# Query projection through flagged weights, rows turned block by block, and a shorter idle stretch at the end, in an eight-core transformer stack

## The chip, the cores and the metric

The kernel runs on the eight cores of one Trainium2 chip, without any exchange between them. Each core has TensorE (PE), VectorE (DVE), ScalarE (ACT), GpSimd (POOL) and SyncE (SP), which runs the DMA queue here. The metric is device microseconds of the slowest core. The kernel before took 230.34 us, the median of three runs (229.94, 230.34 and 258.28).

## The reference

Two sequences of 1024 tokens with 128 features pass four residual steps, each behind a layer norm. All of it is float32.

```
x = x + attn_a(layernorm(x))   # 16 heads of 64, band of +-16 tokens, relative positions
x = x + ffn(layernorm(x))
x = x + attn_b(layernorm(x))
x = x + ffn(layernorm(x))      # the same weights again

ffn(x):     x_prev = x moved by one token
            xr = mu_r*x + (1-mu_r)*x_prev;  xk = mu_k*x + (1-mu_k)*x_prev
            out = sigmoid(xr @ W_r.T) * (square(relu(xk @ W_k.T)) @ W_v.T)

attn_b(x):  q, k, v = split(x @ w_qkv + b_qkv), 16 heads of 8
            q = elu(q) + 1;  k = elu(k) + 1
            out = sum_j (rope(q)_i . rope(k)_j) / (q_i . k_j) * v_j,  then @ w_out + b_out
```

## The kernel before

Four cores share one sequence. Each computes attn_a, the first FFN and the keys and values of attn_b for all 1024 tokens, but the queries of attn_b, its output and the last FFN for its own 256 tokens and the one before them (257 columns, `NQ`). Which quarter is its own comes as data: `mine` is a table of four flags, one of them 1. The program is the same on all cores, so the kernel picks its quarter by multiplying with the flags. The order of each engine is written out by hand, with semaphores between engines; there is no scheduler.

**Stages.** attn_a works in two chunks of 512 tokens (`c` = 0, 1) and eight pairs of heads (`p`). The softmax is spread over DVE, POOL and ACT; its last GpSimd step is `norm` (L457). `weigh_values` (L711) and `values_out` (L721) follow on PE. The results leave PSUM through ACT (`evac_even`, L1077) and DVE (`evac_odd`, L1356).

**Units.** The first FFN and the keys and values of attn_b run in three units of four, two and two blocks of 128 tokens (units 0, 1 and 2). For a unit DVE takes statistics and normalises its blocks one by one (`normalise`, L1392: `norm_first` ahead of the FFN, `norm_mid` ahead of attn_b). PE turns them (`turn_in` L730, `turn_mid` L770), and ACT copies them out of PSUM (`turned` L1090, `turned_mid` L1120; the latter fills `x3`, all tokens of the attn_b input with features on the partitions). Before the change the last block's normalisation alone signals, and PE waits for it ahead of its first transpose. `gate_key_mixed` (L750, L754) multiplies with the gate and key weights of the FFN, `value` (L762) with its value weights, `project` (L780) with the key and value weights of attn_b. DVE then does `square_relu` (L1431, L1433), `log_sigmoid` (L1418), `add_bias` (L1451, L1453), `gate` (L1424, L1426), `elu_one` (L1463) and `value_bias` (L1458). GpSimd rotates the keys (`rotation`, L468 to L474) and multiplies keys with values (`features`, L481).

**Queries.** `select_queries` (L1470, L1473) on DVE sums the four quarters of `x3`, each times its flag, into `x3q`, 257 columns: three quarters when units 0 and 1 are turned, the last when unit 2 is. `project_queries` (L794) multiplies `x3q` with two weights, the query weights and the same with the columns swapped in pairs (for the rotation). DVE adds the bias and forms elu + 1 in three steps (L1547 twice, L1550; ACT's exponential L1198 between), and masks it (L1552). ACT takes the swapped half (L1202).

**Quotients.** 32 steps: `den` (L921) gives four denominators, ACT inverts three of them (logarithm L1207, exponential L1212), DVE one (L1557), and `z` (L960) multiplies with the features.

**The end.** `last_outputs` (L941) completes the core's own 384 rows (three blocks, the first for its last row only) in PSUM banks 3 to 5, DVE takes statistics and normalises (L1581), PE turns (L993), ACT copies (L1243) and scales the single column of the token before the own ones with `has_prev` (L1244), and the second FFN follows (L1001, L1004, L1009).

**Idle products.** `stay_warm` (L592) puts bf16 products of 512 columns, whose result nobody reads, where PE would wait. Their numbers stand in `WARM_TAIL` and `WARM_END`.

Of the kernel before, what the change touches and what calls it, by code (L numbers as in the profile page):

```python
# [58 lines left out]
WARM_TAIL = (6, 2, 12, 4, 3)  # L59
WARM_DEN = (3, 3)  # L60
WARM_END = (2, 14, 3, 3)
# [95 lines left out]
def program(nc, ins, out_dram, xn_dram, rel_dram, rotated_dram):  # L157
    ctx = ExitStack()
    with ctx:
# [94 lines left out]
        r_buf = arena[:].rearrange("p (k h t) -> p k h t", k=BLK, h=ROWG)  # L254
        sm_flat = sm[:].rearrange("p a k w h -> p (a k w h)")
# [61 lines left out]
        x4_ps, out_stored = sems("x4_ps out_stored")  # L317
# [103 lines left out]
        def _(pool):  # L421
# [120 lines left out]
            for c in range(NC):  # L542
# [10 lines left out]
                if c == 0:  # L553
# [7 lines left out]
                    g.memset(idle_late, 0.0).then_inc(idle_zeroed, 1)  # L561
            rotation(0)
# [23 lines left out]
        def _(pe):  # L586
# [139 lines left out]
            def turn_in(u):  # L726
                first, n, at, _ = unit_rows(u)
                t.wait_ge(f_xh, u + 1)
                for k in range(n):
                    mm = t.transpose(ps[:, UNIT_BANKS[u][0], k * P:(k + 1) * P], xh[:, at.start + k, :], ident[:])  # L730
                mm.then_inc(f_tps, 1)
# [33 lines left out]
            def turn_mid(u):  # L765
                first, n, at, _ = unit_rows(u)
                t.wait_ge(b_xh, u + 1)
                t.wait_ge(f_ls, u + 1)
                for k in range(n):
                    mm = t.transpose(ps[:, UNIT_BANKS[u][0], k * P:(k + 1) * P], xh[:, at.start + k, :], ident[:])  # L770
                mm.then_inc(b_tps, 1)
# [19 lines left out]
            def project_queries():  # L791
                t.wait_ge(x3_sel, QUARTERS)
                for k, w in enumerate((R["wqkv"][:, 0:E], R["wq_swap"])):
                    t.matmul(ps[:, k, 0:NQ], w, x3q, start=True, stop=True).then_inc(qp_ps, 1)  # L794
# [105 lines left out]
            value(2)  # L900
            stay_warm(idle_late, WARM_TAIL[2], 4)
# [3 lines left out]
            project_queries()  # L905
# [63 lines left out]
            t.wait_ge(mq_first, 1)  # L969
            den(0)  # L970
            stay_warm(idle_late, WARM_DEN[0], DVE_BANKS[1])
            den(1)
            t.wait_ge(qp_swap, 1)
# [17 lines left out]
            t.wait_ge(f_xh, LAST)  # L991
            for k in range(QSEL):
                mm = t.transpose(ps[:, 1, k * P:(k + 1) * P], xh4[:, k, :], ident[:])  # L993
            mm.then_inc(f_tps, 1)
# [18 lines left out]
        def _(act):  # L1013
# [188 lines left out]
            a.activation(q_elu[:, 1, :], ps[:, 1, 0:NQ], ACT.Identity, bias=R["bq"][:, 1:2]).then_inc(qp_swap, 1)  # L1202
# [39 lines left out]
            a.wait_ge(f_tps, LAST)  # L1242
            a.copy(fx4[:, P:], ps[:, 1, P:QSEL * P]).then_inc(f_tev, 1)  # L1243
            a.activation(fx4[:, P - 1:P], ps[:, 1, P - 1:P], ACT.Copy, scale=R["has_prev"]).then_inc(f_tev, 1)  # L1244
# [11 lines left out]
        def _(dve):  # L1256
# [130 lines left out]
            def normalise(u, src, mv_s, rstd_s, xh_s):  # L1387
# [3 lines left out]
                for k in range(n):  # L1391
                    ins_ = d.tensor_scalar(xh[:, at.start + k, :], src(k), mv[:, first + k, 0:1], rstd[:, first + k:first + k + 1],  # L1392
                                           ALU.subtract, ALU.mult)
                ins_.then_inc(xh_s, 1)
# [70 lines left out]
            def select_queries(quarter):  # L1465

                mine = R["mine"][:, quarter:quarter + 1]
                src = x3[:, quarter * OWN:quarter * OWN + NQ]
                if quarter == 0:
                    d.tensor_scalar(x3q, src, mine, None, ALU.mult).then_inc(x3_sel, 1)  # L1470
                else:
                    d.wait_ge(x3_sel, quarter)
                    d.scalar_tensor_tensor(x3q, src, mine, x3q, ALU.mult, ALU.add).then_inc(x3_sel, 1)  # L1473

# [56 lines left out]
            d.wait_ge(b_tev, 2)  # L1531
            for quarter in range(QUARTERS - 1):
                select_queries(quarter)
# [5 lines left out]
            elu_one(1)  # L1539
            value_bias(1)  # L1540
# [68 lines left out]
```

## Time and profile before

| | |
|---|---|
| time, median of three runs | 230.34 us |
| the profiled execution's own time | 232.59 us |
| its span, slowest core (core 1) | 230.8 us |
| spans of the other seven cores | 227.3 to 228.9 us |
| busy, PE / DVE / ACT / POOL | 216.9 / 156.0 / 134.7 / 102.1 us |
| chain that ended last | PE 64%, ACT 16%, DVE 8%, POOL 3%, DMA 3%, issue 3% |

The page of the profile describes one execution on its slowest core. A chain row gives the start, the duration and what ran, merged over equal instructions in a row; "issue" is time in which the engine waited for nothing that the profile shows. A float32 product is two instructions on PE in the timeline, except for a transpose. Busy PE includes the idle products.

### The profile page before, as it was taken

How to read it: one execution, taken by the hardware profiler on the slowest of the kernel's cores; microseconds unless marked ns; L12 is line 12 of the kernel's file. 1: busy time of each engine (PE TensorE's matmuls, PEld its weight loads, DVE VectorE, ACT ScalarE, POOL GpSimd, SP SyncE). 2: the span in 40 equal slices, each digit the busy share in tenths (PEclk: the TensorE clock that was granted, in tenths of full speed). 3: DMA queues.
4: the chain of work that ended last, by engine and by line, in shares of the span. 5: the costliest groups of instructions: out<-in, count | busy, mean ns of one | idle time of the engine just before them, and what ended most of it. 6: DMA issues, size and time to landing. Idle time of an engine off the chain costs nothing.

```text
span 230.8 us, 5043 instructions; the slowest of 8 cores (227.3 to 230.8 us)
## 1 busy us (share of the span) xinstructions
PE 216.9 (94%) x2020; PEld 146.5 (63%) x2020; DVE 156.0 (68%) x270; ACT 134.7 (58%) x228; POOL 102.1 (44%) x130
## 2 busy tenths in 40 slices
PE   7979999699999999999989997988999999999993
PEld 3565567477799976676889995753444444444752
DVE  5672679766341158889853636969999898998433
ACT  2415577636731129998752242428999798898212
POOL 4102149948539305464700820084999996020000
PEclk9999999889999999999999999999999999999998
DMA  6959599915599100000000000000050000000000
GB/s 121 265 180 235 123 275 319 183 27 186 110 221 196 31 0 3 0 3 0 4 0 3 0 3 0 1 0 3 23 161 25 0 4 0 3 0 0 3 0 23
DMA packets 12694, 15.77 MB, mean 68 GB/s; under 512 B 864, under 2 KB 9600, under 8 KB 12288
## 3 DMA queue, kind: packets, MB, share of 16 engines
q1 hardware_dynamic: 12672, 15.46, 27.5%
q8 instruction: 16, 0.26, 0.5%
q14 instruction: 6, 0.05, 0.1%
HBM read 12.49 MB, written 2.97 MB: 67 GB/s over the span
## 4 chain that ended last, share of the span: by engine, by line
PE 64%; ACT 16%; DVE 8%; POOL 3%; DMA 3%; issue 3%; SPq 1%; DVEq 0%; ACTq 0%
PE ps L721 13%; PE ps L711 7%; PE ps L960 6%; ACT arena L1207 6%; PE ps L658 6%; ACT arena L1212 6%; PE ps L654 6%; PE ps L921 5%; PE ps L675 5%; DMA x_tok<-in_x 3%; PE ps L623 3%; PE ps L689 3%; PE ps L592 2%; PE ps L967 2%; ACT kt L1056 1%
## 5 line engine op out<-in xcount | busy, mean ns | idle before, releaser
L1557 DVE RECIPROCAL arena<-ps 128x257 f32<-128x257 f32 x32 | 54.5, 1753 | 4.0 <-PE ps L921 4.0
L960 PE MATMUL ps<-arena,pt 128*64 128x257 f32 x256 | 34.6, 392 | 0.0
L452 POOL TENSOR_TENSOR sm<-sm,mx 128x512 f32<-128x512 f32 x16 | 16.7, 1044 | 32.3 <-DVE mx L1343 32.2
L721 PE MATMUL ps<-wvo,arena 128*128 128x128 f32 x256 | 30.6, 277 | 0.0
L721 PEld LDWEIGHTS ps<-wvo,arena 128*128 128x128 f32 x256 | 29.4, 192 | 0.7
L1207 ACT ACTIVATE arena<-ps 128x771 f32<-128x771 f32 x32 | 26.0, 813 | 5.3 <-PE ps L921 5.3
L1212 ACT ACTIVATE arena<-arena 128x771 f32<-128x771 f32 x32 | 27.1, 846 | 0.8
L960 PEld LDWEIGHTS ps<-arena,pt 128*64 128x64 f32 x256 | 15.6, 136 | 15.0 <-issue 9.7
L921 PE MATMUL ps<-xw,kbuf 32*128 32x257 f32 x256 | 22.9, 427 | 1.5 <-ACT arena L1207 1.4
L447 POOL TENSOR_TENSOR rm<-rm,mask 128x512 f32<-128x512 f32 x12 | 13.5, 1148 | 22.2 <-DMA rm<-relative 22.2
L1356 DVE COPY arena<-ps 128x512 f32<-128x512 f32 x16 | 10.9, 686 | 18.0 <-PE ps L711 18.0
L921 PEld LDWEIGHTS ps<-xw,kbuf 32*128 32x128 f32 x256 | 10.0, 183 | 14.0 <-ACT arena L1207 10.7
L711 PE MATMUL ps<-pt,xw 64*128 64x128 f32 x256 | 17.7, 282 | 1.0 <-ACT pt L1067 0.7
L658 PEld LDWEIGHTS ps<-xT,band 128*128 128x128 f32 x64 | 11.7, 190 | 10.6 <-issue 4.5
L654 PE MATMUL ps<-xT,band 128*128 128x512 f32 x32 | 17.5, 628 | 0.8 <-ACT xT L1038 0.8
L481 POOL TENSOR_TENSOR pt<-late 128x512 f32<-128x512 f32 (+2 forms) x24 | 17.8, 772 | 0.5 <-POOL late L474 0.2
L658 PE MATMUL ps<-xT,band 128*128 128x272 f32 x64 | 17.7, 399 | 0.1
L711 PEld LDWEIGHTS ps<-pt,xw 64*128 64x128 f32 x256 | 15.4, 187 | 3.3 <-issue 1.7
L1077 ACT COPY arena<-ps 128x512 f32<-128x512 f32 x16 | 9.4, 586 | 12.5 <-PE ps L711 12.5
L468 POOL TENSOR_TENSOR late<-kbuf,rest_in 128x256 f32<-128x256 f32 (+1 forms) x3 | 2.7, 907 | 27.7 <-DVE kbuf L1463 27.7
L1339 DVE TENSOR_TENSOR sm<-ps,rm 128x512 f32<-128x512 f32 x16 | 10.8, 678 | 6.1 <-PE ps L675 6.1
L1056 ACT COPY kt<-ps 64x544 f32<-64x544 f32 x22 | 13.3, 606 | 2.4 <-PE ps L658 2.1
(192 smaller groups left out, 362.2 us busy)
## 6 DMA issues: line engine op xcount, KB each, us to landing
rm<-relative SPq DMA_DIRECT2D x12, 256.0 KB, 7.0
xw<-normalised SPq DMA_DIRECT2D x4, 512.0 KB, 10.6
relative<-fbuf SPq DMA_DIRECT2D x6, 264.0 KB, 2.6
rest_in<-in_rest SPq DMA_DIRECT2D x1, 1543.5 KB, 15.0
band<-in_band SPq DMA_DIRECT2D x1, 1028.0 KB, 9.7
xw<-rotated SPq DMA_DIRECT2D x8, 128.5 KB, 2.6
rm<-relative SPq DMA_DIRECT2D x8, 128.0 KB, 3.6
arena<-in_value SPq DMA_DIRECT2D x1, 1024.0 KB, 11.0
```

Source lines behind the costliest of these rows:

```text
L452: g.tensor_tensor(sm[:, n % 2], sm[:, n % 2], over_window, ALU.subtract).then_inc(sub_done, 1)
L481: ins_ = g.tensor_tensor(wf[:, quad % 2, r, first:first + n], rk[:, first:first + n, at].unsqueeze(3).broadcast_to([P, n, DB, DB]), v_tok[ ...
L654: t.matmul(ps[:, 0, :], wq[:, p * P:(p + 1) * P], xT[:, HALO + c * CH:HALO + (c + 1) * CH], start=True, stop=True).then_inc(q_ps, 1)
L658: mm = t.matmul(ps[:, 1 + k, 0:KH], wk[:, p * P:(p + 1) * P], xT[:, c * CH + k * KH:c * CH + (k + 1) * KH], start=True, stop=True)
L711: mm = t.matmul(ps[:, STEP_BANKS[c][v % 2] + par, w * P:(w + 1) * P].rearrange("p (g t) -> p g t", t=SUB), xwin[rows, c, win, :], pt[rows, ...
L721: mm = t.matmul(ps[:, Y_BANKS[c * 2 + k // 2], (k % 2) * P:(k % 2 + 1) * P], zh[:, h, k * P:(k + 1) * P], wvo[:, h, :], start=(h == 0), st ...
L921: mm = t.matmul(ps[:, bank, 0:NQ], kT[rows, jb * P:(jb + 1) * P], mq[rows, quad, :], start=True, stop=True)
L960: mm = t.matmul(ps[h * D:(h + 1) * D, Z_BANKS[pair], 0:NQ], wf[:, quad % 2, r, jb].rearrange("p a d -> p (a d)"), r_buf[:, jb, r, :], star ...
L1056: ins_ = a.copy(kt_bufs[buf][rows, par, :].rearrange("p (a t) -> p a t", a=2), ps[rows, 1:3, 0:KH])
L1207: a.activation(r_buf[:, jb, 0:ACT_ROWS, :], ps[:, ACT_BANK:ACT_BANK + ACT_ROWS, 0:NQ], ACT.Ln).then_inc(ln_done, 1)
L1212: a.activation(v, v, ACT.Exp, scale=-1.0).then_inc(r_act, 1)
L1557: d.reciprocal(r_buf[:, s % BLK, ACT_ROWS, :], ps[:, DVE_BANKS[s % 2], 0:NQ]).then_inc(r_dve, 1)
```

## The change

Five things are changed.

1. The flags go into the weights. GpSimd multiplies the two query weights with each of the four flags (eight products of 128x128, kept in `own_w` over the space of `rm`, whose last reader is the last score addition). PE multiplies all four quarters of `x3` with the flagged weights and adds them up in PSUM, in banks 5 and 6. Three quarters stand behind `value(2)`, the last behind `turn_mid(2)`. `select_queries` and `x3q` are gone. `WARM_TAIL` goes from 12 to 0 idle products in the first of these places and from 4 to 2 in the second.
2. `normalise` signals after each block, and PE waits for each block ahead of its own transpose.
3. DVE does `norm_mid(2)` ahead of `value_bias(1)`.
4. As bank 6 is now also one of the denominators' banks, the wait for the swapped query stands ahead of `den(0)`; it stood behind `den(1)`.
5. At the end nine idle products stand ahead of the transposes instead of 16, and two behind them instead of three. The first block is turned into bank 3, the others into bank 1, and ACT scales the single column ahead of its copy.

How the rows of DVE (VectorE) stand between the relu of unit 2 and the query's bias, before (`qt` holds `x3q`, `late` the value bias's result, `L1392` is `norm_mid`):

```order
L1392 TENSOR_SCALAR fbuf<-x_tok,mv,rstd 128x128 x2
L1470 TENSOR_SCALAR qt<-x,rest_in 128x257
L1473 SCALAR_TENSOR_TENSOR qt<-x,rest_in,qt 128x257 x2
L1431 TENSOR_SCALAR fbuf<-ps 128x256
...
L1463 SCALAR_TENSOR_TENSOR kbuf<-kbuf 128x256
L1458 TENSOR_TENSOR late<-ps,rest_in 128x256
L1392 TENSOR_SCALAR fbuf<-x_tok,mv,rstd 128x128 x2
L1473 SCALAR_TENSOR_TENSOR qt<-x,rest_in,qt 128x257
L1547 TENSOR_SCALAR sm<-ps,rest_in 128x257
```

and now:

```order
L1409 TENSOR_SCALAR fbuf<-x_tok,mv,rstd 128x128 x2
L1447 TENSOR_SCALAR fbuf<-ps 128x256
...
L1479 SCALAR_TENSOR_TENSOR kbuf<-kbuf 128x256
L1409 TENSOR_SCALAR fbuf<-x_tok,mv,rstd 128x128 x2
L1474 TENSOR_TENSOR late<-ps,rest_in 128x256
L1547 TENSOR_SCALAR sm<-ps,rest_in 128x257
```

The four rows on `qt` are gone, and the norm stands ahead of the value bias.

PE (TensorE) behind `project(1)`, before (`mask` marks idle products, `kbuf` the key transposes, `qt` the query products):

```order
L762 MATMUL ps<-rest_in,fbuf 128x128 x2
L592 MATMUL ps<-mask 128x512 x12
L788 MATMUL ps<-ident,kbuf 128x128 x2
L770 MATMUL ps<-ident,fbuf 128x128 x2
L592 MATMUL ps<-mask 128x512 x4
L794 MATMUL ps<-qt,rest_in 128x257 x2
```

and now (`rm` holds `own_w`):

```order
L770 MATMUL ps<-rest_in,fbuf 128x128 x2
L802 MATMUL ps<-x,rm 128x257 x6
L796 MATMUL ps<-ident,kbuf 128x128 x2
L778 MATMUL ps<-ident,fbuf 128x128 x2
L600 MATMUL ps<-mask 128x512 x2
L802 MATMUL ps<-x,rm 128x257 x2
```

Six query products stand where the 12 idle ones were, and the last two follow the last transposes.

POOL (GpSimd) now, from the new products to the second rotation; before, the list was the same without its first row:

```order
L568 TENSOR_SCALAR rm<-rest_in 128x128 x8
L471 TENSOR_TENSOR late<-kbuf,rest_in 128x512
L473 TENSOR_TENSOR late<-kbuf,rest_in 128x256 x2
L477 TENSOR_TENSOR late<-late 128x512
L484 TENSOR_TENSOR pt<-late 128x256 x4
L471 TENSOR_TENSOR late<-kbuf,rest_in 128x256
```

The eight products stand between the last softmax step and the first rotation. The diff, without unchanged surroundings:

```diff
-WARM_TAIL = (6, 2, 12, 4, 3)
+WARM_TAIL = (6, 2, 0, 2, 3)
+QUERY_BANKS = (5, 6)
-WARM_END = (2, 14, 3, 3)
+WARM_END = (2, 7, 2, 3)
...
+        own_w = rm[:].rearrange("p k a w h -> p (k a w h)")[:, 0:QUARTERS * 2 * E].rearrange("p (i a e) -> p i a e", i=QUARTERS, a=2)
...
-        x4_ps, out_stored = sems("x4_ps out_stored")
+        x4_ps, out_stored, own_w_done = sems("x4_ps out_stored own_w_done")
...
+            g.wait_ge(s_added, NC * NP_)
+            for quarter in range(QUARTERS):
+                for k, w in enumerate((R["wqkv"][:, 0:E], R["wq_swap"])):
+                    ins_ = g.tensor_scalar(own_w[:, quarter, k], w, R["mine"][:, quarter:quarter + 1], None, ALU.mult)
+            ins_.then_inc(own_w_done, 1)
...
             def turn_in(u):
-                t.wait_ge(f_xh, u + 1)
                 for k in range(n):
+                    t.wait_ge(f_xh, first + k + 1)
...
             def turn_mid(u):
-                t.wait_ge(b_xh, u + 1)
                 for k in range(n):
+                    t.wait_ge(b_xh, first + k + 1)
...
-            def project_queries():
-                t.wait_ge(x3_sel, QUARTERS)
-                for k, w in enumerate((R["wqkv"][:, 0:E], R["wq_swap"])):
-                    t.matmul(ps[:, k, 0:NQ], w, x3q, start=True, stop=True).then_inc(qp_ps, 1)
+            def project_queries(quarter):
+                for k in range(2):
+                    mm = t.matmul(ps[:, QUERY_BANKS[k], 0:NQ], own_w[:, quarter, k, :], x3[:, quarter * OWN:quarter * OWN + NQ],
+                                  start=(quarter == 0), stop=(quarter == QUARTERS - 1))
+                    if quarter == QUARTERS - 1:
+                        mm.then_inc(qp_ps, 1)
...
+            t.wait_ge(own_w_done, 1)
+            for quarter in range(QUARTERS - 1):
+                project_queries(quarter)
-            project_queries()
+            t.wait_ge(b_tev, len(UNITS))
+            project_queries(QUARTERS - 1)
...
+            t.wait_ge(qp_swap, 1)
-            t.wait_ge(qp_swap, 1)
...
-            t.wait_ge(f_xh, LAST)
             for k in range(QSEL):
-                mm = t.transpose(ps[:, 1, k * P:(k + 1) * P], xh4[:, k, :], ident[:])
-            mm.then_inc(f_tps, 1)
+                t.wait_ge(f_xh, BLK + k + 1)
+                mm = t.transpose(ps[:, 1 if k else OUT_BANK, k * P:(k + 1) * P], xh4[:, k, :], ident[:])
+                if k != 1:
+                    mm.then_inc(f_tps, 1)
...
-            a.activation(q_elu[:, 1, :], ps[:, 1, 0:NQ], ACT.Identity, bias=R["bq"][:, 1:2]).then_inc(qp_swap, 1)
+            a.activation(q_elu[:, 1, :], ps[:, QUERY_BANKS[1], 0:NQ], ACT.Identity, bias=R["bq"][:, 1:2]).then_inc(qp_swap, 1)
             def log(s):
...
+            a.activation(fx4[:, P - 1:P], ps[:, OUT_BANK, P - 1:P], ACT.Copy, scale=R["has_prev"]).then_inc(f_tev, 1)
+            a.wait_ge(f_tps, LAST + 1)
-            a.activation(fx4[:, P - 1:P], ps[:, 1, P - 1:P], ACT.Copy, scale=R["has_prev"]).then_inc(f_tev, 1)
...
                 for k in range(n):
-                    ins_ = d.tensor_scalar(xh[:, at.start + k, :], src(k), mv[:, first + k, 0:1], rstd[:, first + k:first + k + 1],
-                                           ALU.subtract, ALU.mult)
-                ins_.then_inc(xh_s, 1)
+                    d.tensor_scalar(xh[:, at.start + k, :], src(k), mv[:, first + k, 0:1], rstd[:, first + k:first + k + 1],
+                                    ALU.subtract, ALU.mult).then_inc(xh_s, 1)
             def norm_first(u):
...
-            def select_queries(quarter):
-                mine = R["mine"][:, quarter:quarter + 1]
-                src = x3[:, quarter * OWN:quarter * OWN + NQ]
-                if quarter == 0:
-                    d.tensor_scalar(x3q, src, mine, None, ALU.mult).then_inc(x3_sel, 1)
-                else:
-                    d.wait_ge(x3_sel, quarter)
-                    d.scalar_tensor_tensor(x3q, src, mine, x3q, ALU.mult, ALU.add).then_inc(x3_sel, 1)
...
-            d.wait_ge(b_tev, 2)
-            for quarter in range(QUARTERS - 1):
-                select_queries(quarter)
+            norm_mid(2)
-            norm_mid(2)
-            d.wait_ge(b_tev, 3)
-            select_queries(QUARTERS - 1)
-                d.tensor_scalar(dst[:, 0, :], ps[:, 0, 0:NQ], R["bq"][:, 0:1], 0.0, ALU.add, bound).then_inc(signal, 1)
+                d.tensor_scalar(dst[:, 0, :], ps[:, QUERY_BANKS[0], 0:NQ], R["bq"][:, 0:1], 0.0, ALU.add, bound).then_inc(signal, 1)
...
             for k in range(QSEL):
-                ins_ = d.tensor_scalar(xh4[:, k, :], x4[:, k, :], mv[:, k, 0:1], rstd[:, k:k + 1], ALU.subtract, ALU.mult)
-            ins_.then_inc(f_xh, 1)
+                d.tensor_scalar(xh4[:, k, :], x4[:, k, :], mv[:, k, 0:1], rstd[:, k:k + 1], ALU.subtract, ALU.mult).then_inc(f_xh, 1)
```

## Rows read from the trace of the kernel before

**Rows 1.** The head of the profile's page: span of the core shown and range of all cores.
```profile
span 230.8 us, 5043 instructions; the slowest of 8 cores (227.3 to 230.8 us)
```
**Rows 2.** Windows of core 1: stretch, length, busy per engine, granted PE clock, DMA share, GB/s.
```profile
46.00:49.00 3.00, 3.00 (x31) 2.33 (x23) 2.15 (x4) 0.49 (x2) 1.08 (x2) 0.64 0.27 60
```
**Rows 3.** Chain of waits, 138 to 158 us: start, duration, what ran.
```profile
145.91 0.43 DVE fbuf L1431
...
151.15 0.45 PE ps L770 x2
...
151.62 0.38 ACT x L1120
...
152.03 0.55 DVE qt L1473
...
152.62 0.71 PE ps L794 x2
...
154.41 0.44 DVE pr L1550
```
**Rows 4.** Timeline of PE, 136 to 160 us: start, duration, instructions, idle time before.
```profile
144.84 1.03 PE L754 MATMUL ps<-fx,mixed_w 128*128 128x256 f32 x4
...
147.47 2.75 PE L592 MATMUL ps<-mask 128*128 128x512 bf16 x12
```
**Rows 5.** Timelines of DVE and ACT, 136 to 160 us.
```profile
150.13 0.96 DVE L1392 TENSOR_SCALAR fbuf<-x_tok,mv,rstd 128x128 f32<-128x128 f32 x2
...
149.79 0.20 ACT L1085 ACTIVATE rstd<-lnv 128x2 f32<-128x2 f32 x1
```
**Rows 6.** Timeline of POOL, 136 to 160 us.
```profile
149.82 0.72 POOL L468 TENSOR_TENSOR late<-kbuf,rest_in 128x256 f32<-128x256 f32 x1 [15.79 <-DVE kbuf L1463]
150.50 0.98 POOL L470 TENSOR_TENSOR late<-kbuf,rest_in 128x128 f32<-128x128 f32 x2
...
152.43 1.50 POOL L481 TENSOR_TENSOR pt<-late 128x128 f32<-128x128 f32 x4
```
**Rows 7.** Timelines of DVE and POOL, norm blocks beside feature products at 131 us.
```profile
131.80 1.14 DVE L1392 TENSOR_SCALAR fbuf<-fbuf,mv,rstd 128x128 f32<-128x128 f32 x2
...
131.65 2.38 POOL L481 TENSOR_TENSOR pt<-late 128x256 f32<-128x256 f32 x4 [0.17 <-POOL late L474]
```
**Rows 8.** Timelines of DVE and POOL, a sum with two SBUF inputs at 103 us.
```profile
103.16 1.23 DVE L1426 TENSOR_TENSOR x_tok<-fbuf 128x512 f32<-128x512 f32 x1
...
102.81 1.04 POOL L457 TENSOR_TENSOR x<-x,rtot 128x512 f32<-128x512 f32 x1
```
**Rows 9.** Line 438 (min/median/max ns), then timelines of POOL, DVE and PE, 116 to 128 us.
```profile
L438 POOL TENSOR_SCALAR mixed_w<-rest_in x2: 602/604/606, 56.1 to 57.2; 128x128 f32<-128x128 f32 x2
...
127.27 1.27 POOL L468 TENSOR_TENSOR late<-kbuf,rest_in 128x512 f32<-128x512 f32 x1 [11.90 <-DVE kbuf L1463]
...
116.15 1.10 DVE L1392 TENSOR_SCALAR fbuf<-x_tok,mv,rstd 128x128 f32<-128x128 f32 x4
117.97 0.69 DVE L1356 COPY arena<-ps 128x512 f32<-128x512 f32 x1 [0.71 <-PE ps L711]
...
119.23 3.74 PE L721 MATMUL ps<-wvo,arena 128*128 128x128 f32 x32
```
**Rows 10.** The end: three chain rows, then timelines of DVE and ACT.
```profile
219.49 3.45 PE ps L592 x16
222.94 0.33 PE ps L993 x3
...
223.92 1.14 PE ps L1001 x8
...
221.24 1.05 DVE L1581 TENSOR_SCALAR fbuf<-ps,mv,rstd 128x128 f32<-128x128 f32 x3 [0.67 <-ACT rstd L1240]
...
223.31 0.37 ACT L1243 COPY fbuf<-ps 128x256 f32<-128x256 f32 x1 [2.17 <-PE ps L993]
223.58 0.27 ACT L1244 ACTIVATE fbuf<-ps,rest_in 128x1 f32<-128x1 f32 x1
```

## The prediction

> **What bounds the kernel now.** I read four views in this order. First the page's head and the granted clock: the profiled span is that of one core that is 230.8 us long while the shortest is 227.3 [rows 1]. That core ran at 0.64 of the full TensorE clock in a stretch in the middle [rows 2], in code that the change leaves alone. The execution took 232.59 us, of which 230.8 are span and 1.8 lie around it. It stands 2.25 above the median of 230.34; without that core's loss the others would put it near the median. So I take differences from this trace and subtract them from the median.
>
> Second, the chain of waits. Up to 140 us it runs through TensorE's value products, which follow each other without a gap (32 passes in 3.74 from 119.23 [rows 9]), so nothing can be won there, only lost. Between 140 and 156 us comes the passage of the last two token blocks (unit 2) through gate, second norm and query projection: short operations that hand over to each other [rows 3]. Then follow the 32 quotient steps, where ScalarE and TensorE take turns; whatever the passage gives or costs is handed on through them, as the same work starts earlier. Last comes the closing FFN, again a chain of single operations [rows 10].
>
> Third, the timelines of TensorE, VectorE and ScalarE inside the passage, to see who is late at each hand-over [rows 4, 5]; and GpSimd's, because it runs beside VectorE [rows 6 to 9].
>
> **The three early selections are worth nothing.** They go from VectorE: 1.4 us, ending where the relu of unit 2 starts at 145.91 [rows 3]. But that relu also needs TensorE's key products, which end at 144.84 + 1.03 = 145.87 [rows 4]. With the selections gone VectorE waits for TensorE instead and saves 0.04 at most.
>
> **Turning block by block.** Two turned blocks take 0.45 behind the normalisation [rows 3], three in a row behind other products 0.33 [rows 10], so one more costs 0.11 and one alone 0.34. When the first block is turned while the second is normalised, 0.11 is won. Before the gate products of unit 2 this moves everything of TensorE forward by 0.11, the relu too (145.80). VectorE is then busy without a gap until the second norm, so 0.11 is carried on. At the second norm of unit 2 the same 0.11 comes once more. In the units before, the transposes stand in a full TensorE queue: nothing.
>
> **The second norm ahead of the value bias.** Its scale is ready when ScalarE ends at 149.99 [rows 5], now 149.88; the norm could start some 0.04 earlier still. That does not help, for the norm is held by GpSimd. Its two blocks take 0.96 here [rows 5], against 1.10 for four when GpSimd is idle [rows 9]. GpSimd's first rotation product ends at 149.82 + 0.72 = 150.54, the second at 150.99 [rows 6]; the last norm block ends at 151.09, 0.1 behind. The rotation starts on VectorE's preceding result and so moves by 0.11 as well. The norm ends at 150.98: 0.11 won, none for the reordering (at most 0.08 more, if it slips in ahead).
>
> **The last selection.** From there: 0.05 to TensorE, 0.34 for the last block, 0.02 and ScalarE's copy of 0.38, 0.05 to TensorE: the last quarter of the queries starts at 151.82. Before it was 152.62, behind a selection of 0.55 with its hand-overs [rows 3]. **Won by here: 0.80.** The work taken over by the weights is on TensorE: three quarters more, two products each, two passes per product, 12 passes. The keys' four passes of 256 columns took 1.03 [rows 4], 0.26 each with the last one's own latency in it, so 12 take 3.1 at most; by the idle products, whose 512 columns pass in 3.45 / 16 = 0.22 [rows 10], 2.6. They stand where 12 idle products of 2.75 us stood, from 147.47 [rows 4], now 147.36. They end between 150.0 and 150.5, the two key transposes 0.22 later; the norm's last block comes at 150.98: at least 0.2 of cover. The final pair of query products is the old pair with the old 0.71 to its first signal.
>
> **A new collision.** VectorE's sum of the query's two halves has two inputs in SBUF. It started at 154.41 [rows 3], with GpSimd's feature products over at 152.43 + 1.50 = 153.93 [rows 6]. Now it would start at 153.61, while those products end at 153.82, moved by only 0.11. At 103.16 a product of this kind took 1.23 and ended 0.54 after GpSimd's end at 103.85 [rows 8]; 0.54 for 512 columns is 0.27 for 257. The sum ends at 154.09 and not 154.04: 0.05 lost (bounds 0 and 0.21). The Trainium skill (SBUF — State Buffer, Who interferes with whom) says that VectorE instructions with two SBUF inputs contend with GpSimd's reads; by that rule too the 0.05 is lost, and the trace agrees with its 1.23. The wait for the swapped query ahead of the first denominator costs nothing: ScalarE's copy ends 0.6 before the masked query does. Head: 0.75.
>
> **The eight multiplications on GpSimd.** Each is 0.60 [rows 9], 4.8 us in all. Before the first rotation, at 127.27, GpSimd is idle for 11.90 [rows 9]; that idle time starts at 115.37 with the end of the last softmax product, so they run to 120.2 and delay nothing of GpSimd's own. But the norm of unit 0, four blocks in 1.10 at 116.15 (same rows), now lies beside them. At 131.80 two such blocks took 1.14 beside feature products without a pause between them, 2.38 for four [rows 7]: one block gets through at each end of a GpSimd instruction. So the four blocks end at the ends 116.57, 117.17, 117.77 and 118.37, the last near 118.45 and not 117.25. The PSUM copy behind it, 0.69, then ends at 119.14 (it ended at 118.66), and TensorE reads its result at 119.23 [rows 9]. The cover is 0.1 thick. I cost it at nothing; bounds 0 and 0.1 by these rows, and far more if they mislead (below).
>
> **The end.** Sixteen idle products run from 219.49 to 222.94, though the norm's three blocks are ready at 221.24 + 1.05 = 222.29 [rows 10]. Nine end at 221.43. Two blocks are now turned before the third is ready, in a bank of its own for the single column, whose scaling (0.27) falls before 222.4, off the path. Third block: 222.29 + 0.05 + 0.34 = 222.68; copy, 0.02 + 0.37: 223.07; TensorE at 223.12 in place of 223.92. **Won: 0.80.** Two idle products of 0.22 in place of three end before that. Bounds: 0.65 (the idle products alone) and 0.80. All behind is unchanged.
>
> **Sum.** 0.75 + 0.80 = 1.55. The profiled time of 232.59 would become 231.0 with the same clock loss; the median of 230.34 becomes **228.8**. 2%, about what a measurement of this kernel can tell from no change, would be 4.6 us.
>
> **Rivals.**
> - TensorE becomes the bound of the passage. The first two query passes took 0.71, with their weights loaded behind a wait [rows 3]. If all 12 new passes cost 0.36, they end at 147.36 + 4.3 = 151.66, and four transposes (0.67) behind them at 152.33 instead of 151.37: the head's gain is gone and 0.2 more, 228.8 + 0.96 = 229.75. Against it: the keys' passes change weights each time too and took 0.26 at most. Chance 0.08.
> - Slower than before: GpSimd's eight multiplications hold VectorE's norm of unit 0 until the burst is over. The norm then ends at 120.2 + 1.1 = 121.3, the copy at 122.0, and TensorE's value products start 2.75 late: 228.8 + 2.75 = 231.55. It decides as soon as the norm ends later than about 120.1; there the gains are used up. Against it stand rows 7, where the second block did not wait for the third and fourth GpSimd product. Chance 0.06. The Trainium skill (same page and section) states that the order of issue decides who blocks; were the whole burst to count as issued first, this rival's time would follow, and rows 7 show the two taking turns instead.
> - One core loses clock in the middle, as in [rows 2], in most of the timed executions: 228.8 + 2.25 = 231.05. The profiled execution looks so, the runs of 229.94 and 230.34 cannot. Chance 0.07.
> - The head's gain is swallowed by the quotient loop, because something with a fixed start (GpSimd's features, the stored queries) decides there; only the end remains: 229.55. The chain names neither. Chance 0.06.
> - The forecast: 0.70. Others 0.03.
>
> **Numbers.** Two undisturbed runs differ by 0.4 (229.94 and 230.34), so the forecast alone, with the unsure terms of its sum (0.1 up, 0.35 down), spans about 228.2 to 229.5. With the rivals that swallow the head's gain and the spread around them the range is 227.9 to 230.1. Over 2% faster needs three times the sum: 0.03. Over 2% slower needs 4.6 us, more than any rival gives: 0.03. Within: 0.94.
>
> **What would show it.** Profile after: the relu of unit 2 released by TensorE and not following VectorE's own work; the second norm's two blocks again near 0.5 each, ending with GpSimd's rotation products; the last query pair directly behind ScalarE's copy; the norm of unit 0 stretched from 1.1 to some 2.3 us, with TensorE's value products behind it still unbroken; in the closing FFN 0.83 us from the norm's end on VectorE to the first gate product, where it was 1.63. It is wrong if TensorE shows a gap near 119, if turn passes are still waited for by the norm, or if the granted clock drops in the thinner stretch before the closing gate products.

## The result and the profile after

The changed kernel takes **229.16 us**, the median of 20 runs (lowest 228.14), beside 230.92 for the kernel before in as many runs on the same chip (lowest 229.68). The ratio is 0.9919, with a 95% interval of 0.9898 to 0.9941: 1.87 us won, 1.4 to 2.4. The medians are taken over all runs; the ratio leaves out four runs of 250 us and more (three before, one after), in which the chip was in a slower state (in the one after, the granted clock of its slowest core was 0.819). Forecast were 228.8 us and a gain of 1.55. Of the 0.36 by which the time lies above the forecast none is a smaller gain: the median of three from which it was counted was 230.34, and that of twenty is 230.92.

The head of the page and two of the eight cores of the profiled execution (230.1 us in all, of which the page shows the span) answer to [rows 1]:

```profile
span 228.3 us, 5026 instructions; the slowest of 8 cores (225.7 to 228.3 us)
```

```profile
core 3: 225.7 us, clock 1.000
...
core 5: 228.3 us, clock 0.998
```

Again one core is longer than the rest, 2.6 us longer than the shortest. Such a distance would drown every term of the forecast, so I first looked for where it arises. I cut every core's execution into stages at instructions of the chain: the last first-residual sum of unit 2 (L1389 after), the first denominator product (L936), the end of `last_outputs` (L956), the first product of the closing FFN (L1017), the last DVE operation. The stages behind the first cut agree on all eight cores within 0.01 us. The stage ahead of it lasts 137.3 us on core 7 and 139.9 on core 5, and that is the whole difference between these two cores. The slowest core is thus the one with the longest way to the first cut, and a time of the slowest core carries that with it. Against core 7, core 5 is 0.8 us late by 13 us and loses the other 1.8 between 43 and 49 us, the stretch of [rows 2]. There PE stands still for 1.40 us from 44.10, in the middle of its score products. The granted clock is 1.00 there, so this is not the loss of [rows 2], and the profile does not show what PE waited for. The edits below are read from the stages.

| stage, us | before | after | gain |
|---|---|---|---|
| values: from attn_b's norm of unit 0 to the cut | 24.67 | 24.61 | 0.06 |
| passage: from there to the first denominator product | 14.55 | 13.76 | 0.79 |
| quotient loop | 64.13 | 64.13 | 0 |
| last outputs to the first product of the closing FFN | 4.41 | 3.65 | 0.76 |
| from there to the last DVE operation | 4.70 | 4.70 | 0 |
| sum of the gains | | | 1.61 |

The stages give 1.61, inside the 1.4 to 2.4 of the timed runs.

The chain of waits of core 5 of the kernel after, through the passage (start, duration, what ran), against [rows 3]:

```profile
143.97 0.88 PE ps L762 x4
144.85 0.02 issue
144.87 0.44 DVE fbuf L1447
...
149.09 0.97 DVE fbuf L1409 x2
150.07 0.04 issue
150.11 0.33 PE ps L778
150.44 0.43 PE ps L600 x2
...
150.90 0.71 PE ps L802 x2
...
152.69 0.49 DVE pr L1550
...
153.20 0.39 DVE xw L1552
```

The relu (L1447) now stands 0.02 behind the key products of PE, which released it. Behind the second norm one transpose of 0.33 stands where two took 0.45, and between it and the last query pair (L802) lies ACT's copy alone; the chain goes through the two idle products (L600, 0.43) that PE passes beside it. The selection with its 0.55 and its hand-overs is gone.

GpSimd in the same stretch answers to [rows 6] (timeline: start, duration, instructions, idle time before):

```profile
148.78 0.72 POOL L471 TENSOR_TENSOR late<-kbuf,rest_in 128x256 f32<-128x256 f32 x1 [15.61 <-DVE kbuf L1479]
149.46 0.99 POOL L473 TENSOR_TENSOR late<-kbuf,rest_in 128x128 f32<-128x128 f32 x2
150.53 0.72 POOL L477 TENSOR_TENSOR late<-late 128x256 f32<-128x256 f32 x1
151.39 1.50 POOL L484 TENSOR_TENSOR pt<-late 128x128 f32<-128x128 f32 x4
```

The first rotation product ends at 149.50; the norm's first block, started at 149.09, ended at 149.59. Its second ended at 150.06, 0.1 behind the second rotation product. The query's sum starts at 152.69, 0.2 before the feature products end at 152.89, as forecast.

The end, in the chain of the same core, against [rows 10]:

```profile
219.51 0.42 DVE fbuf L1581
...
219.98 0.96 PE ps L1008 x3
220.95 0.43 PE ps L600 x2
...
221.41 1.16 PE ps L1017 x8
```

DVE's norm runs from 219.51 for 1.05 us to 220.56, and the first product starts 0.85 behind it. In [rows 10] it started 1.63 behind. The chain goes through the first norm block only, since PE starts to turn at 219.98 and the chain then stays on PE.

### The profile page after: what moved, and what is told of

Read it like the earlier page. It is cut to its first block, busy times and chain, and to the rows that moved or that the text cites. A ratio compares the mean times of both kernels' runs of the same rounds, so it can differ in the third digit from the quotient of the medians.

```text
span 228.3 us, 5026 instructions; the slowest of 8 cores (225.7 to 228.3 us)
## 1 busy us (share of the span) xinstructions
PE 213.6 (94%) x2010; PEld 145.2 (64%) x2010; DVE 154.2 (68%) x266; ACT 134.7 (59%) x228; POOL 106.8 (47%) x138
## 4 chain that ended last, share of the span: by engine, by line
PE 64%; ACT 17%; DVE 7%; POOL 4%; issue 3%; DMA 3%; SPq 1%; DVEq 0%; ACTq 0%
PE ps L729 13%; PE ps L719 7%; PE ps L975 6%; ACT arena L1223 6%; PE ps L666 6%; ACT arena L1228 6%; PE ps L662 6%; PE ps L936 5%; PE ps L683 5%; PE ps L631 3%; DMA x_tok<-in_x 3%; PE ps L697 3%; PE ps L982 2%; ACT kt L1072 1%; POOL sm L455 1%
## 5 line engine op out<-in xcount | busy, mean ns | idle before, releaser
L936 PE MATMUL ps<-xw,kbuf 32*128 32x257 f32 x256 | 22.9, 427 | 1.5 <-ACT arena L1223 1.4
L936 PEld LDWEIGHTS ps<-xw,kbuf 32*128 32x128 f32 x256 | 10.0, 183 | 14.0 <-ACT arena L1223 10.7
L683 PE MATMUL ps<-kt,qt 128*32 128x128 f32 x384 | 13.4, 276 | 1.4 <-issue 1.4
```

What stands on the lines that cost most here:

```text
L683: mm = t.matmul(ps[j * SUB:(j + 1) * SUB, 5 + p % 2, k * P:(k + 1) * P].rearrange("p (w h) -> p h w", h=2), qt_bufs[buf][:, q0:q0 + SUB], ...
L936: mm = t.matmul(ps[:, bank, 0:NQ], kT[rows, jb * P:(jb + 1) * P], mq[rows, quad, :], start=True, stop=True)
```

## The experiments

Unless another number is given, a stage is as in the kernel after (13.76 for the passage, 3.65 for the end, 24.61 for the values) and the same on all eight cores within 0.03. Two conventions differ between my expectations and the table: where they quote the passage as 14.18 after and 14.97 before, it is counted from the start of the sum L1389, which takes 0.42, and where they quote 3.63 or 4.43 for the end, it is taken between rows of the chain. Single times of one execution (228.1 to 230.1 us) carry the difference of the cores in them, and no verdict rests on one.

### The two parts of the end

`b_idle9` is the kernel before with nothing but the number of idle products changed, `b_end` the kernel before with the whole edit of the end. Nine and 16 idle products are the sums of the first two numbers of `WARM_END`; the third is the number behind the transposes.

```
# b_idle9, against the kernel before
-WARM_END = (2, 14, 3, 3)
+WARM_END = (2, 7, 3, 3)
# b_end, against the kernel before
-WARM_END = (2, 14, 3, 3)
+WARM_END = (2, 7, 2, 3)
+                t.wait_ge(f_xh, LAST + k)
+                mm = t.transpose(ps[:, 1 if k else OUT_BANK, k * P:(k + 1) * P], xh4[:, k, :], ident[:])
...
```

> The kernel before, with nine idle products instead of 16 ahead of the last three transposes and nothing else. Theory (TensorE was late there by its own idle products): from the end of last_outputs' products on TensorE to the first gate product of the closing FFN 4.43 us before; the three transposes now start behind the norm (0.05 + 0.55 for three), then the copy and the column, so 3.6 + 0.4: about 4.0, 0.42 won. My prediction's lower bound for the end (0.65 by the idle products alone) would be 3.8. Rival (the idle products keep the clock up and something else was late): no gain or a lower granted clock in the last 10 us.

> The kernel before with the whole change at the end (nine idle products, blocks turned one by one, single column from its own bank, two idle products behind) and nothing of the rest. Theory: the same stretch takes 3.63 us as in the changed kernel, 0.80 won, and the passage of unit 2 keeps its 14.97. Rival (the two parts share a gain, for instance because the clock differs): less than 0.7 or more than 0.9.

The end took 4.03 in `b_idle9` and 3.65 in `b_end`; all else is as before, the passage of 14.55 too. The chain of `b_idle9`, core 3:

```profile
218.72 1.06 DVE fbuf L1581 x3
219.77 0.04 issue
219.82 0.55 PE ps L993 x3
220.36 0.65 PE ps L592 x3
221.01 1.14 PE ps L1001 x8
```

With seven idle products fewer PE does wait for the norm, but then it turns three blocks and passes three idle products before the copy is used: 1.23 from the norm's end to the first product. So the idle products alone are worth 0.38, and the transposes ahead of the last block, the separate column and the third idle product behind them the other 0.38 together. `b_end` has the whole gain without any other part of the change: the parts add up, and the granted clock, 0.997 or more on every core, shows no loss from the thinner stretch.

### The three early selections

`a_select3` is the kernel after with the three early selections put back on DVE; their result is read by nobody.

```
+            def select_queries(quarter):
...
+            d.wait_ge(b_tev, 2)
+            for quarter in range(QUARTERS - 1):
+                select_queries(quarter)
```

> The changed kernel with the three early selections back on VectorE in their old place (their result is read by nobody). Theory (they were hidden behind TensorE's key products): the passage from the end of the first residual sum of unit 2 to the first denominator product stays at 14.18 us, within 0.05. Rival (VectorE bounds the passage, the removal of 1.4 us mattered): 0.3 to 1.4 us longer.

The passage took 13.76, the same as without them. The chain of core 7 shows how they fit:

```profile
142.93 0.49 DVE qt L1489
143.42 0.01 issue
143.42 0.44 DVE fbuf L1447
```

They end at 143.42, and PE's key products (timeline: 142.36 for 1.03) end at 143.39: the relu starts behind both. Their removal is worth nothing because PE is as late as they are.

### The last selection and the flagged weights

`a_old_query` is the kernel after with the old query path: four selections on DVE, one pair of query products, the twelve idle products again, no multiplications on GpSimd.

```
-WARM_TAIL = (6, 2, 0, 2, 3)
+WARM_TAIL = (6, 2, 12, 4, 3)
-                    ins_ = g.tensor_scalar(own_w[:, quarter, k], w, R["mine"][:, quarter:quarter + 1], None, ALU.mult)
...
+            d.wait_ge(b_tev, 3)
+            select_queries(QUARTERS - 1)
```

> The changed kernel with its query projection undone: all four selections on VectorE, one pair of query products with unflagged weights (still into banks 5 and 6), 12 and 4 idle products again, no multiplications on GpSimd. Theory (the last selection is the whole value of the flagged weights): the passage is 0.60 us longer than the changed kernel's 14.18, thus 14.78; by the selection and its hand-overs 0.55 to 0.65. Rival (the early ones count too): over 0.9.

The passage took 14.44, so the flagged weights give 0.68, where the forecast's sum has 0.58 for them, less 0.05 for the collision of the query's sum. Chain of core 6:

```profile
149.44 0.34 PE ps L773
...
149.81 0.38 ACT x L1124
...
150.22 0.67 DVE qt L1477
...
150.93 0.71 PE ps L797 x2
```

The expectation had 0.55 to 0.65. The selection takes 0.67 here, against 0.55 in [rows 3]. It has two inputs in SBUF, and both times it stands beside GpSimd's rotation sum. Timelines of POOL, the kernel before (core 1) and `a_old_query` (core 6):

```profile
151.56 0.72 POOL L474 TENSOR_TENSOR late<-late 128x256 f32<-128x256 f32 x1
...
149.87 0.73 POOL L477 TENSOR_TENSOR late<-late 128x256 f32<-128x256 f32 x1
```

Both times the selection ends 0.28 to 0.29 behind that sum: at 152.57 behind 152.28, and at 150.88 behind 150.60. With GpSimd idle the same operation takes 0.49 (L1489 above). So with the old query path the turning brings the copy for the selection 0.22 ahead, but the rotation sum, and with it the selection's end, only about 0.1: the passage of 14.44 is 0.11 below the old 14.55. The weights take that hold away too. They are worth 0.68 with the turning and 0.57 without it; the latter is the passage of `a_whole_order` below, 13.98, against 14.55.

### The order of norm and value bias

`a_bias_first` is the kernel after with DVE's value bias of unit 1 ahead of the norm again.

```
-            norm_mid(2)
...
+            norm_mid(2)
```

> The changed kernel with the value bias of unit 1 ahead of the second norm of unit 2 again. Theory (GpSimd's rotation products decide when the norm's blocks end): the norm starts later by up to 0.05 and ends where it did; the passage stays at 14.18 us within 0.03. Rival (the norm's start decides): 0.05 to 0.4 longer.

The passage took 13.76 and the norm 0.97: nothing, as forecast.

### Turning block by block

`a_whole_units` lets the norm's last block signal for the unit's transposes again. `a_whole_order` does the same but with the two waits ahead of `turn_mid` in the order of the kernel before.

```
# a_whole_units, against the kernel after
+                t.wait_ge(f_xh, first + n)
-                    t.wait_ge(f_xh, first + k + 1)
...
                 t.wait_ge(f_ls, u + 1)
+                t.wait_ge(b_xh, first + n)
-                    t.wait_ge(b_xh, first + k + 1)
# a_whole_order: as above, but in turn_mid
+                t.wait_ge(b_xh, first + n)
                 t.wait_ge(f_ls, u + 1)
```

> The changed kernel in which TensorE waits for the last block of a unit ahead of its transposes again (in both norms of the first FFN and attn_b; the end is left as changed). Theory: 0.11 longer at each of the two turns of unit 2, 14.40 in all. Rival (the waits between transposes cost as much as they give): the same 14.18 or less. A second rival: 0.22 per turn, 14.62.

> As a_whole_units, but with the two waits ahead of the second norm's transposes in the order of the kernel before (norm first, then the gate's). There the transposes started 0.14 us behind the norm instead of 0.05, and the passage took 14.055. Theory (0.11 per turn; the rest of the 0.30 was the order of the waits, less the 0.05 of the collision that a later query avoids): 13.76 + 0.22 - 0.05 = 13.93. Rival (turning block by block is worth 0.15 per turn): 14.05 again.

The passage took 14.06 in `a_whole_units`, 0.30 more than after, and 13.98 in `a_whole_order`, 0.22 more. In the count of the table the expectations were 13.98 (second rival 14.20) and 13.93 (rival 14.05). The second run gives the price of two turns at 0.11 each; the 0.05 that was to be saved there did not come, since the query's sum took 0.43 again but the masking behind it 0.43 instead of 0.38.

The two turns are not both those of unit 2. Between the cut and the gate products of unit 2 PE turns unit 2 for the FFN and then unit 1 for attn_b (`turn_mid`, L770 before and L778 after), and the latter ends last. Chains of the kernel before (core 1) and after (core 5):

```profile
142.97 0.61 DVE fbuf L1392 x2
...
143.63 0.45 PE ps L770 x2
```

```profile
142.04 0.36 DVE fbuf L1409
142.40 0.14 issue
142.53 0.49 PE ps L778 x2
143.03 0.94 PE ps L758 x8
```

Counted from the cut, the norm of unit 1 ends at 2.76 in both. Its transposes end at 3.25 before and 3.14 after, and the gate products start at 3.09 and 2.98. Unit 2 was turned by 2.57 and by 2.46. Its turning has a share all the same: ACT's copy of it ended at 2.98 before, from which the gate products could not have started until 3.03, so by an estimate from these rows 0.05 of the 0.11 needs both turns.

The rest of `a_whole_units`, 0.08, is the order of two waits, visible behind the norm. Chain of `a_whole_units`, core 3:

```profile
148.29 0.98 DVE fbuf L1409 x2
149.27 0.14 issue
149.41 0.41 PE ps L778 x2
```

Chain of `a_whole_order`, core 1:

```profile
148.36 0.97 DVE fbuf L1409 x2
149.33 0.04 issue
149.38 0.44 PE ps L778 x2
```

Where the wait that is met late comes second, 0.14 passes until the transposes start; where it comes first, 0.04. Both kernels also have a values stage of 24.68 instead of 24.61. That is in a row of the kernel before which the prediction passed over (chain, core 1):

```profile
133.13 0.31 PE ps L730 x2
```

and in the same place of the kernel after (core 5):

```profile
132.26 0.22 PE ps L738 x2
```

The two transposes of unit 1 stand between value products. The norm that they need ended at 132.94 [rows 7], and PE's weight load for the first of them starts at 133.00, 0.05 behind it; after the change it starts at 131.99, ahead of the norm's end at 132.08. Turned block by block they take 0.09 less of PE's time, of which the stage keeps 0.06; where the rest goes was not followed.

### The multiplications beside the norm of unit 0

The forecast had the norm of unit 0 stretched from 1.1 to 2.3 us by the eight products on GpSimd, one block per GpSimd instruction. It took 1.10 to 1.16. The timelines of DVE and POOL, core 5 of the kernel after:

```profile
115.28 1.10 DVE L1409 TENSOR_SCALAR fbuf<-x_tok,mv,rstd 128x128 f32<-128x128 f32 x4
...
114.45 4.72 POOL L568 TENSOR_SCALAR rm<-rest_in 128x128 f32<-128x128 f32 x8
```

The rows from which I had inferred the rule [rows 7] have products of two tensors on GpSimd; these have one tensor and a number per partition. Four kernels take that apart. `a_mult_tt` does the same eight multiplications with the flag as a second, broadcast tensor. `a_rot_late` moves the rotation and the features of unit 1 on GpSimd behind the first two query steps (`bound_queries`: it waits for the swapped query and forms its two bounds), which leaves GpSimd idle during the second norm of unit 2. `a_beside_ts` and `a_beside_tt` are `a_rot_late` with three products of 256 columns put into that idle time, with one tensor or with two; nobody reads their result.

```
# a_mult_tt, against the kernel after
-                    ins_ = g.tensor_scalar(own_w[:, quarter, k], w, R["mine"][:, quarter:quarter + 1], None, ALU.mult)
+                    ins_ = g.tensor_tensor(own_w[:, quarter, k], w, R["mine"][:, quarter:quarter + 1].broadcast_to([P, E]), ALU.mult)
# a_rot_late, against the kernel after
             first_features(0)
+            bound_queries()
             rotation(1)
             first_features(1)
             turn_queries()
# a_beside_ts, against a_rot_late
             first_features(0)
+            g.wait_ge(b_elu, 2)
+            for n in range(3):
+                g.tensor_scalar(spare_w[:, n, :], R["wqkv"][:, 0:2 * E], R["mine"][:, 0:1], None, ALU.mult)
# a_beside_tt has in its place
+                g.tensor_tensor(spare_w[:, n, :], R["wqkv"][:, 0:2 * E], R["wqkv"][:, E:3 * E], ALU.mult)
```

> The changed kernel in which GpSimd forms the eight flagged weights with TENSOR_TENSOR (the flag broadcast as a second tensor from SBUF) instead of TENSOR_SCALAR. In the changed kernel the norm of unit 0 beside the TENSOR_SCALAR products took 1.10 us and not the 2.3 I had forecast. Theory (only GpSimd instructions with two tensor inputs hold VectorE's norm): the norm's four blocks take 2.0 to 2.6 us now, one block per GpSimd instruction, and TensorE's value products start at most 0.1 late. Rival (what matters is something else in the rotation and feature products, their access pattern or a just written input): 1.1 to 1.3 us again.

> The changed kernel with GpSimd's rotation and features of unit 1 moved behind its first two steps on the swapped query, so that GpSimd rests while VectorE normalises unit 2 for the second time. Theory (GpSimd's rotation products hold the norm): the two blocks take 0.60 us instead of 0.97, and the passage gets 0.37 shorter, 13.8 us; the sum of the query halves takes 0.43 again instead of 0.48. The time against the kernel before falls from a ratio of 0.992 to about 0.990. Rival (the moved GpSimd work is missed in the quotient loop, or holds VectorE's sum or the reciprocals there): the passage gains but the loop, from the first denominator product to the end of last_outputs' products, gets 0.2 to 1 us longer.

> The kernel with the late rotation, and in the place and at the time of the old rotation three TENSOR_SCALAR products of 256 columns on GpSimd whose result nobody reads. Theory (GpSimd's TENSOR_SCALAR, one tensor input, lets VectorE's norm through): the norm's two blocks take 0.60 to 0.75 us, the passage 13.40 to 13.55. Rival (any GpSimd instruction holds the norm to its end): about 1 us or more, each block ending with a GpSimd product.

> The same with three TENSOR_TENSOR products of 256 columns with two tensors from SBUF. Theory (two tensor inputs on GpSimd hold the norm, one block per instruction): each block ends with a GpSimd product of some 0.7 us, the two take 1.0 to 1.4 us, the passage 0.4 to 0.8 us longer than 13.40. Rival (only the access patterns of the rotation, with broadcasts inside, hold it): 0.60 to 0.75.

Core 0 of `a_mult_tt`, timelines of DVE and POOL:

```profile
114.31 1.42 DVE L1409 TENSOR_SCALAR fbuf<-x_tok,mv,rstd 128x128 f32<-128x128 f32 x4
...
113.46 2.90 POOL L568 TENSOR_TENSOR rm<-rest_in 128x128 f32<-128x128 f32 x8
```

The second tensor makes the norm 1.42 to 1.43 on all cores, less than the expected 2.0 to 2.6 and more than the rival's 1.1 to 1.3. From the second block on each ends 0.08 us behind the end of a GpSimd product: block ends at 115.02, 115.37 and 115.73, product ends at 114.93, 115.29 and 115.65. So the mechanism of the forecast exists. What I had not known is the pace: these products take 0.40 us each and follow each other every 0.36, where the one-tensor form takes 0.60. So the norm is stretched by 0.3 and not by 1.2, and the copy behind it, which had 0.1 to spare at 2.3 us, was never in danger. The values stage was 24.60, the passage 13.76.

The second norm of unit 2 in `a_rot_late` (core 6), `a_beside_ts` (core 5) and `a_beside_tt` (core 1), with GpSimd idle and beside the two kinds of products:

```profile
147.20 0.60 DVE L1413 TENSOR_SCALAR fbuf<-x_tok,mv,rstd 128x128 f32<-128x128 f32 x2 [0.39 <-ACT rstd L1105]
```

```profile
147.33 0.71 DVE L1417 TENSOR_SCALAR fbuf<-x_tok,mv,rstd 128x128 f32<-128x128 f32 x2 [0.39 <-ACT rstd L1109]
...
147.03 2.72 POOL L580 TENSOR_SCALAR rm<-rest_in 128x256 f32<-128x256 f32 x3 [15.63 <-DVE kbuf L1487]
```

```profile
147.22 1.18 DVE L1417 TENSOR_SCALAR fbuf<-x_tok,mv,rstd 128x128 f32<-128x128 f32 x2 [0.39 <-ACT rstd L1109]
...
146.91 2.10 POOL L580 TENSOR_TENSOR rm<-rest_in 128x256 f32<-128x256 f32 x3 [15.62 <-DVE kbuf L1487]
```

Alone the two blocks take 0.60, beside GpSimd's rotation 0.97, beside one-tensor products 0.71, beside two-tensor products 1.18. The passage follows: 13.40, 13.76, 13.50 and 13.98, the last two as expected. In `a_beside_tt` both blocks end 0.08 behind a product (147.72 and 148.40 behind 147.64 and 148.32). In `a_beside_ts` the first block went through in the middle of a product (147.33 to 147.67, the product from 147.03 to 147.96), and only the second ended 0.08 behind that product's end. In the kernel after the same is seen: of the four blocks of unit 0 the first ended 0.08 behind a product and the second in the middle of one on every core, and on five cores of eight the third took 0.06 longer. In turn the product beside them took 0.66 to 0.72 instead of 0.60. The Trainium skill (SBUF — State Buffer, Who interferes with whom) says that a VectorE `tensor_scalar` can run in a mode that takes the port pair shared with GpSimd, and that the one issued first then has it "for the whole instruction". By that rule the first block of `a_beside_ts`, issued 0.29 behind the product's start, would have waited for its end. With two tensors on GpSimd the traces agree with the rule (0.08 behind each end), with one tensor only in part. What decides there whether a block passes was not settled by any run.

`a_rot_late` is also the best of all these kernels: its passage took 13.40, 0.36 less than after (expected were 0.37), the loop stayed at 64.13, so its rival did not come, and the query's sum took 0.43 because no feature product was beside it. By the stages it stands 1.97 below the kernel before. Its time, 228.94 in 12 runs beside 230.49 in 17 of the kernel before, gives a ratio of 0.9925 (0.9884 to 0.9966). That interval holds both 1.61 and 1.97, so the timed runs do not show the 0.36; the stages of eight cores do.

## Why the prediction was right, and where not

**The three early selections:** forecast 0 to 0.04, measured 0.00 (`a_select3`), for the reason given: PE releases the relu.

**Turning block by block:** forecast 0.22 in the passage, measured 0.22 (`a_whole_order`), but the first 0.11 of it **by luck**. It was forecast at unit 2's own first norm; the transposes that end last ahead of its gate products are those of unit 1's second norm, which happen to be two blocks as well. The step "in the units before, the transposes stand in a full TensorE queue: nothing" **was wrong** there, and it **missed 0.06** in the values stage. There the queue is full, but the norm is held by feature products and comes just at the transposes of unit 1. A full queue says that PE is not idle in sum, not that none of its instructions waits.

**Norm ahead of the value bias:** forecast 0, measured 0.00.

**Last selection:** by the last query pair 0.80 was to be won, and 0.79 was: from the cut to the pair it is 11.02 us after and was 11.81 before. But that is the difference of two whole kernels. Of the 0.80 the turning is 0.22, which leaves 0.58 for the selection, and 0.57 was measured (`a_whole_order` against the kernel before). Taken back alone it costs 0.68, because GpSimd's rotation sum holds the selection's end in either kernel, which the forecast did not see. The twelve query passes ended in time: they ran from 146.44 for 2.77 us, to 149.21, the transposes of the keys behind them to 149.42, 0.64 ahead of the norm's end.

**The collision of the query's sum:** forecast 0.05, measured 0.05 (0.48 instead of 0.43). But the masking L1552 behind it took 0.39 instead of 0.44, so that the path lost nothing. The forecast priced the one operation and took it that the next keeps its length. In every run the two take, within 0.01, either 0.43 and 0.43 or 0.48 and 0.38; why the second gets shorter no run shows. That is the difference between 0.75 forecast and 0.79 measured for the passage: the pair's 0.79 is passed on whole.

**The eight multiplications:** cost 0 forecast and 0 found, but **the step behind it was wrong**: the norm took 1.10 to 1.16 us and not 2.3. I had carried a rule from two-tensor products to one-tensor products and then put their duration into it. The stretch was one of the signs by which the profile was to show the steps, and that sign failed. The bound of 0.1 and the rival of 231.55 rested on a hold that these instructions exert only in part.

**The end:** forecast 0.80, measured 0.76. Of the missing 0.04 one half is the hand-over from PE to ACT's copy, which took 0.04 and not 0.02. The other half is in the base: the chain row of [rows 10] has the first product at 223.92, PE's timeline at 223.90. The lower bound of 0.65 for "the idle products alone" **was wrong**: that part by itself gives 0.38. I had taken the 0.65 by which the idle products outlast the norm as the gain. Of it 0.05 goes into the hand-over, and three transposes that start behind a wait take 0.55 where they took 0.33 behind idle products: 0.65 - 0.05 - 0.22 = 0.38. The 0.33 stood in [rows 10], and 0.55 follows from the 0.45 for two in [rows 3].

**The rivals:** TensorE did not become the bound (0.64 of cover). The burst held no block of the norm beyond the end of one product. The loop took 64.13 in all kernels, and passed the head's gain on in full. A core lost clock as in [rows 2] in one of the 19 undisturbed runs (0.992, in that of 230.33 us) and not in most; in the others the mean granted clock was 0.996 or more on every core.

**Base:** the median of three runs was 0.58 below that of twenty. The range held because it had room for that, not because I had seen it. The sum, 1.55 beside the 1.61 of the stages, is close because its misses have both signs: 0.06 too little in the values stage, 0.04 too little in the passage and 0.04 too much at the end.

## What to carry to other kernels

On eight cores compare stages that begin and end at the same instruction, core by core: here they agree within 0.01 us where the time of the slowest core moves by 2. A price taken from one kind of instruction on GpSimd does not hold for another kind, and a form that looks dearer can be the cheaper one; look at its operands before carrying a row over. When a chain is shortened, ask for each operation that moves what it now runs beside, and for each full queue whether one of its instructions still waits.

## What the runs showed of the hardware

- On GpSimd a float32 product of 128x128 with a number per partition takes 0.60 us, and the same product with the number as a broadcast second tensor 0.40, one each 0.36. With 256 columns it is 0.92 against 0.73.
- DVE's float32 `tensor_scalar` from SBUF to SBUF (two blocks, 0.60 alone) is held to the end of GpSimd's two-tensor instructions (1.18), each block ending 0.08 behind, and hardly by one-tensor instructions (0.71).
- DVE's float32 `scalar_tensor_tensor` with two inputs in SBUF, 257 columns, takes 0.49 us with GpSimd idle. Started beside a two-tensor instruction of GpSimd it ended 0.28 to 0.29 behind that one's end, and took 0.54 and 0.66.
- On PE two waits in a row, of which one is met long before, cost 0.04 us from DVE's end to the transposes with the late one first, and 0.14 with the late one second.
